# A two-layer graph network on one core: in the head of the kernel, VectorE's comparison for a made block comes ahead of that step's exchanges of the first sort

## The edit

In the loop of the head on VectorE, `one_hot(a)` is called ahead of the step's sort tasks for every step but the first, where it stays behind them. Nothing changes in the other engines' programs.

```diff
             for a in range(made(0)):
+                if a > 0:
+                    one_hot(a)
                 if a < SIZES[0]:
                     for task in sort_names(0):
                         if SORT_STEP[0][task] == a:
                             sort(0, task)
-                one_hot(a)
+                if a == 0:
+                    one_hot(a)
                 if a == SIZES[0] // 2:
                     eng.wait_ge(s_edges, 64)
                     relative(HB + HEAD // T, NSB)
```

## The program it belongs to

```python
# 12500 nodes x 32 features, 200000 edges, sorted by dst
def _L0(features, row, col, edge_weight):          # row = src, col = dst
    gathered = features[col] * edge_weight[:, None]
    return jax.ops.segment_sum(gathered, row, num_segments=12500)

def _L1(x, edge_src, edge_dst, edge_sh, edge_scalars, fc_w1, fc_w2):
    h = relu(edge_scalars @ fc_w1 / sqrt(8)) * sqrt(2)      # 8 -> 256
    w = (h @ fc_w2 / 16).reshape(E, 4, 8, 8)
    ...                                   # products of x[edge_src], edge_sh and w
    return segment_sum(edge_features, edge_dst) * ...

x = layernorm(x + _L0(x, src, dst, edge_weight))
x = layernorm(x + _L1(x, src, dst, edge_attr_4, edge_attr_8, fc_w1, fc_w2))
```

## Baseline

| | before |
|---|---|
| time, median of 3 (lowest to highest) | 3759.13 us (3755.8 to 3760.09) |
| profiled execution: time, span | 3763.37 us, 3761.6 us |
| PE / DVE / ACT / POOL busy over the span | 80% / 79% / 72% / 71% |
| first 100 us: PE / DVE / ACT / POOL busy | 51.56 / 49.85 / 33.08 / 5.58 us |
| POOL L864, 1184 indirect DMAs: busy | 584.0 + 595.1 us |
| POOL L864: idle before them; of that "issue" | 312.0 + 186.1 us; 174.4 + 174.6 us |
| POOL L864: longest wait, for the head | 116.6 us |

### Its profile

One profiled execution on the slowest core, in us unless ns is written; L12 is line 12 of the kernel. 1 busy time (PEld: TensorE's weight loads), 2 busy tenths in 40 slices (PEclk: granted clock), 3 DMA queues, 4 the chain that ended last, 5 costly groups with the idle time before them and its releaser, 6 DMA issues. The chain is left out here.

```text
span 3761.6 us, 76168 instructions
## 1 busy us (share of the span) xinstructions
PE 3026.2 (80%) x18148; PEld 2227.3 (59%) x18148; DVE 2974.2 (79%) x7157; ACT 2694.1 (72%) x8044; POOL 2664.8 (71%) x2786
## 2 busy tenths in 40 slices
PE   5566688457889987787888888888888888888887
PEld 4444466345566653455666666666666666666666
DVE  4568998877788767765888888888888888888885
ACT  3555667455666667655888888888888888888883
POOL 0577777877777767764777777777777777777771
PEclk9999999999555579867999999999999999999996
DMA  3333444233333311113111111111111111111111
GB/s 91 71 69 71 79 102 98 52 62 60 58 69 74 69 36 25 22 29 73 29 29 26 29 29 29 26 29 29 26 29 29 27 27 29 29 26 29 29 26 22
DMA packets 308798, 168.50 MB, mean 45 GB/s; under 512 B 154256, under 2 KB 300120, under 8 KB 308584
## 3 DMA queue, kind: packets, MB, share of 16 engines
q1 hardware_dynamic: 220520, 120.87, 12.7%
q0 software_dynamic: 88064, 45.26, 9.7%
HBM read 133.33 MB, written 32.55 MB: 44 GB/s over the span
## 5 line engine op out<-in xcount | busy, mean ns | idle before, releaser
L877 POOL DMA_INDIRECT gat<-nodes,gidx x1568 | 1480.2, 944 | 524.8 <-issue 456.8
L1402 PE MATMUL ps_w<-w2s,hT 128*128 128x256 f32 x6272 | 1420.8, 379 | 2.5 <-DVE prod L2011 2.5
L1402 PEld LDWEIGHTS ps_w<-w2s,hT 128*128 128x128 f32 x6272 | 1192.1, 190 | 203.6 <-issue 3.1
L864 POOL DMA_INDIRECT gat<-msgs,sh_sb x592 | 584.0, 987 | 312.0 <-issue 174.4
L864 POOL DMA_INDIRECT red<-msgs,sh_sb x592 | 595.1, 1005 | 186.1 <-issue 174.6
L2017 DVE TENSOR_REDUCE red<-prod 128x192 f32<-128x1536 f32 x392 | 683.0, 1742 | 0.2
L1088 ACT ACTIVATE hT<-ps_h 128x512 f32<-128x512 f32 x784 | 425.5, 595 | 246.7 <-PE ps_h L1391 226.1
L1108 ACT ACTIVATE junk<-iota_sb,nrel 128x128 f32<-128x128 f32 x1568 | 497.2, 392 | 0.1
L975 ACT ACTIVATE comb<-ps_w,wgt 128x32 f32<-128x32 f32 x1184 | 239.9, 288 | 287.0 <-PE ps_w L1196 285.0
L1099 ACT ACTIVATE coef<-gat,sh_sb 128x32 f32<-128x32 f32 x1568 | 417.3, 344 | 0.0
L995 ACT ACTIVATE same<-sh_sb 128x256 f32<-128x256 f32 x888 | 379.0, 514 | 6.8 <-DVE sh_sb L1700 6.1
(11 more groups left out here) (225 smaller groups left out, 4112.2 us busy)
## 6 DMA issues: line engine op xcount, KB each, us to landing
hT<-rel_rows SPq DMA_DIRECT2D x296, 128.0 KB
hs<-es_split SPq DMA_DIRECT2D x294, 96.0 KB
gat<-nodes,gidx POOLq DMA_INDIRECT x1568, 2.4
msgs<-comb SPq DMA_DIRECT2D x296, 64.0 KB
gat<-msgs,sh_sb POOLq DMA_INDIRECT x592
red<-msgs,sh_sb POOLq DMA_INDIRECT x592
es_split<-es_b SPq DMA_DIRECT2D x147, 64.0 KB
es_sb<-es SPq DMA_DIRECT2D x49, 128.0 KB
```

The lines of the kernel that those rows point to most:

```text
L864: nc.gpsimd.indirect_dma_start(out=pulled[q][:, t, :], out_offset=None, in_=msgs[g], in_offset=bass.IndirectOffsetOnAxis(ap=pull_i[g % 2][ ...
L877: nc.gpsimd.indirect_dma_start(out=gat[:, q, t, :], out_offset=None, in_=table, in_offset=bass.IndirectOffsetOnAxis(ap=gidx[:, q, t:t + 1] ...
L1402: last = nc.tensor.matmul(ps_w[:, at, t % 2 * HID:(t % 2 + 1) * HID], hT[:, k % 2, c, t * P:(t + 1) * P], w2s[:, c, :], start=(c == 0), st ...
```

## A guess before measuring

The head was taken to be bound by a VectorE-TensorE ring; savings of 10, 8 and 3 us make 21, less 1 to 2 us allowance: 3759 less 19.5 is about 3740 us, 3733 to 3752 in 8 of 10 cases.

## Timing with the edit

Run time went down by 0.54%.

The changed kernel took 3739.82 us in the median (3729.11 to 3750.18, 7 executions), the kernel before 3759.13 us (3751.12 to 3763.49, 7 executions): ratio 0.9946, 95% interval 0.9929 to 0.9963, so 19.3 us or 0.5% faster.

What follows compares the result with a forecast made beforehand.

Steps and rivals of the forecast that it cites:

- fold, exchanges, comparison and pick form a ring: Head, VectorE and TensorE: comparison (0.48 us), pick (1.92) and fold's answer (0.70) add to the exchanges; comparison first frees the fold.
- The sum of the head: Head: all savings together end it 21 us earlier, near 103 instead of 123.63 us, where the first pull begins.
- the seven stretches: Head, "in" to "back": 1.2 us saved with one exchange, about 1.9 with three to five; 10 us in all.
- the six stretches "back" to "in": Head: last step's comparison goes ahead of two exchanges and the trailing comparison hides; 1.3 us less, six times, or 8.
- the last folds and the picks behind them: End of the head's sort: the two last folds and the picks behind them give 3 us.
- the forecast's least length of 2.2 us: Head, "in" to "back": length is the larger of fold plus pick, about 2.2 us, and exchanges plus 0.7.
- its own prices: Head, "in" to "back": savings stated per stretch, 1.2 us with one exchange, about 1.9 with three to five.
- The allowance of 1 to 2 us: Taken off the 21 us gain for faster steps meeting a late row or window, leaving 19.5 us.
- The rival to the other side: Head: late rows hold up exchanges, 23 steps at about 1.7 us cost 39 against 21 gained; 3777 us; slower given 0.04.
- The gain passes on to the end: After the head: GpSimd pulls almost without a break, so layer 0 moves as a whole and layer 1 behind it.
- one group of waits for TensorE: GpSimd after the head: waits for TensorE as small as 9.3 us in one group, supporting pulls almost without a break.

## Review

### Why the prediction was right

The change took 19.3 us off the median (3759.13 to 3739.82 us) where 3740 us and a range of 3733 to 3752 were forecast. **The main cause:** in the head, the part of the kernel ahead of GpSimd's first pull, two engines hand the keys of a sort to and fro. VectorE exchanges keys, then TensorE turns them (a fold), once "in" and once "back". Between these, TensorE also picks rows of x for the message blocks (a pick), with the result of a comparison on VectorE. Before the change a fold stood behind a pick, the pick behind its comparison, and the comparison behind the exchanges that fed the fold. VectorE waited 40.3 us for folds in all; with the comparison first it waited 15.6 us, and the first pull began at 98.79 us instead of 123.63. With VectorE's order left alone and TensorE's pick put one step late instead, the first pull began at 99.70 us and the kernel took 3738.65 us.

- **That fold, exchanges, comparison and pick form a ring, and that the change takes comparison and pick out of it: right for the most part.** With the comparison first only where a fold's result is taken, the first pull began at 104.99 us; with it first only elsewhere, at 122.94 us and no gain that can be measured (ratio 0.9995, interval 0.9985 to 1.0005). From "back" to "in" one pick stays in the ring: its comparison is done only behind five exchanges, and VectorE still waits 1.2 us for the fold there.
- **The sum of the head: right in its parts, too small in its size.** Forecast were 10 us from the seven stretches between VectorE's work after a fold "in" and that after a fold "back", 8 from the six stretches "back" to "in", 3 from the last folds and the picks behind them: 21. Measured were 12.4 (34.0 to 21.6 us), 9.4 (41.6 to 32.2), 2.3, and 0.8 ahead of the first fold, which the forecast left out: 24.8.
- **The mis-sized terms.** The forecast let "back" to "in" gain 1.3 us each. Five of the six gained 1.70: two picks in a row had held the fold back for 3.22 us from the first pick's weight load (37.65 to 40.87 us), and one pick holds it for 1.52 (36.10 to 37.62). The sixth gained 0.9. From "in" to "back" the forecast's least length of 2.2 us fits a pick's 1.52 and the fold's 0.70 us, though the pick's whole 1.92 us that it names would give 2.6. A stretch reached 1.88 us, as the pick began 0.34 us ahead of VectorE's work on "in" (37.98 and 38.32 us). But the first stretch took 2.59 us and gained 0.8 where 1.2 was forecast, and those with three to five exchanges gained 2.1 each where about 1.9 was. By its own prices these four give 6.9 of the forecast's 10 us and gave 7.1. The other three, for which it states no price, had 3.1 us left and gave 5.3: 1.9 with two exchanges, and 1.7 each where the exchanges spill into a second step.
- **The allowance of 1 to 2 us for steps that meet a late row of targets: not needed.** From 25 to 88 us VectorE waits for no row at all, with up to four rows fetched ahead. The rival to the other side, that the comparison in front waits for a late row in 23 steps and holds up the exchanges, so that the kernel ends at 3777 us, did not come up. Such waits grew from 8.9 to 11.3 us in all, and they lie at the first comparison and behind the end of the sort.
- **The gain passes on to the end: right.** With the first pull held back by 25.5 us of idle writes on GpSimd, and the rest of the head as short as with the change, the kernel took 3763.41 us against 3759.45 of before. Pull follows pull from there on: 1177.6 us busy and 353.6 us of gaps in which GpSimd waited for nothing that the profile shows fill the 1552 us of the stage but for some 21. The forecast leaned on one group of waits for TensorE, 9.3 us; all four groups of them came to 22.9 us before and 11.3 after, still small beside the stage.
- **The time itself was met partly by chance.** The forecast's 19.5 us at the end came from a head that gains too little (21 for 24.8 us) and an allowance that was not needed; the median's 19.3 us are less than the head's 24.8. Timed again, the change was 22.5 us ahead, and the means of all executions (13 of the change, 30 of before) differ by 22.8 us. Executions of one kernel spread by some 20 us, as told below.

The way to find such a ring is the one that the Trainium skill gives in Perfetto Trace Analysis, "Optimization Strategy": look for the gaps of the engine that limits the stretch, name the semaphore that ends each, and make what updates it start sooner. The trace agrees in that, from 31 to 111 us before the change, each of VectorE's gaps of over 2 us (15 gaps, 2.2 to 3.6 us) ended at a fold. It took one more step here, to ask what stood ahead of the fold on TensorE, as the fold itself took 0.7 us from its weight load to VectorE.

### What to carry to other kernels

When two engines hand work to and fro and also share a side stream, look at what stands between the last operation that feeds the handover and the handover itself, on both in-order engines. Side work there lengthens every turn (here one pick held a fold back for 1.5 us and two for 3.2); moved behind the handover, it runs while the other engine works on the answer. It can be put right on either engine: the comparison moved on VectorE brought the first pull forward by 24.8 us, the pick moved on TensorE by 23.9. But halves of such a reordering don't add up: with the comparison first only in the steps that take a fold's result the first pull came 18.6 us earlier, with it first only in the other steps 0.7, and with both 24.8.

A shorter head is worth what it moves the start of the stage that runs without a break. To see whether it moves it, hold that start back alone, as was done here with 25.5 us of idle writes.

### What the runs showed of the hardware that was not expected

Executions of one kernel differ by some 20 us, and the difference went with TensorE's mean granted clock in most series. Over 23 executions of the kernel before, it lay between 0.916 and 0.926, and the time rose by 1.7 us for each 0.001 less (correlation -0.82). Over the 13 of the change it lay between 0.915 and 0.923, with 2.0 us for 0.001 (-0.88). But over the other series of 13 executions of the kernel before, between 0.915 and 0.925, it was 0.3 us for 0.001 (-0.22). So the clock does not account for the whole spread. At 0.923 the kernel before took 3752.6 to 3758.4 us (7 executions of the first of these series), the change 3729.1 and 3734.8 (2). A line with the same slope for the change and these 23 puts them 27 us apart (2.4 us either way), which hints that the medians understate the change.

The low clock lies in the pull stage (view: busy time by stretch, the kernel with the change; the clock is the third number from the end):

```profile
850.00:900.00 50.00, 38.03 (x221) 27.29 (x216) 39.91 (x172) 27.22 (x78) 38.11 (x40) 1.00 0.29 55
900.00:950.00 50.00, 43.13 (x284) 32.39 (x288) 39.06 (x151) 34.26 (x103) 37.81 (x41) 0.69 0.35 64
1100.00:1150.00 50.00, 44.00 (x254) 30.78 (x250) 43.86 (x195) 33.13 (x94) 37.91 (x39) 0.50 0.37 73
```

The granted clock falls from full, 2.4 GHz, to 0.50, 1.2 GHz, after TensorE had become busier (30.2, 38.0 and 43.1 us in three stretches of 50 from 800 us on). Over 900 to 1400 us it is 0.60 to 0.62 in all seven traces. What differs between the traces is how long GpSimd waits for TensorE in the pull stage. The stage took 1552 and 1550 us in two executions of the change, with 11.3 and 12.9 us of such waits. It took 1556 with the comparison first in the fold's steps (12.0) and 1554 with the pull held back (15.7). It took 1562 with the comparison first in the other steps (17.6), 1560 with the pick one step late (21.0), and 1561 before (22.9). The mean granted clock of the stage was 0.84 in the last three and 0.85 in the others. These numbers do not go with the start of the stage: the pick one step late starts it as early as the change and has 1560, the held pull as late as before and has 1554. So nothing shows that the 8.1 us by which the first pair of traces differs there are the change's doing. The same holds for the norm between the layers: it took 45.5 to 45.6 us at a granted clock of 0.61 in three traces, the held pull's among them, and 47.1 to 47.3 us at 0.57 in the other four. What makes the clock and these waits differ from one execution to the next was not found; no run set the clock apart.
